# Scattering weighted expert rows onto the residual in place of a combining stage

### What is the reference?

```python
def _L0_ffn_ref(x, gate_kernel, w0_kernel, w1_kernel, wo_kernel):
    ...
    gate_logits = jnp.einsum('bsd,de->bse', x, gate_kernel)
    top_k_weights, top_k_indices = jax.lax.top_k(gate_logits, TOP_K)
    top_k_weights = jax.nn.softmax(top_k_weights.astype(jnp.float32), axis=-1).astype(x.dtype)
    one_hot = jax.nn.one_hot(top_k_indices, NUM_EXPERTS, dtype=x.dtype)
    combine = jnp.einsum('bsk,bske->bse', top_k_weights, one_hot)
    h0 = jnp.einsum('bsd,edm->bsem', x, w0_kernel)
    h1 = jnp.einsum('bsd,edm->bsem', x, w1_kernel)
    inter = jax.nn.silu(h0) * h1
    return jnp.einsum('bse,bsem,emd->bsd', combine, inter, wo_kernel)
...
x = L0_attn_hidden_states                                    # 8 x 256 x 256, f32
x = x + _L0_attn_ref(_layernorm(x, axis=-1), ...)
x = x + _L0_ffn_ref(_layernorm(x, axis=-1), ...)
```

### What does the change do?

Attention stores each finished residual batch to the output from the SyncE queue. Routing stores the two weights of a token behind its normalised row, which grows from 256 to 258 columns, and makes a list of target tokens, where an empty row of a block gets an index past the last token. The expert stage picks a row's weight out of the two, scales the output row by it while it leaves PSUM, and its scatter adds in DRAM to the stored residual, with a bounds check that drops empty rows. The pair rows and the combining stage go; the loop of 39 blocks is written out, so indices are read in place and no longer copied by GpSimd.

```diff
@@ attention, SyncE @@
             if prepares(b, g):
                 move_q(turn_of(b, g) + 2, g % 2)
+            if g == 3 and b > 0:
+                store_residual(b - 1)
...
+        def store_residual(b):
+            sp.wait_ge(y_added, b + 1)
+            sp.dma_start(t["out"][b].rearrange("(t p) e -> p t e", p=P),
+                         x_all[:, b * TT:(b + 1) * TT, :]).then_inc(r["out_started"], 16)
...
+        store_residual(LAST)
@@ route @@
-            nc.scalar.dma_start(t["xn"].rearrange("(t p) e -> p t e", p=P)[:, tiles, :], xn[:, tiles, :]).then_inc(xn_out, 16)
+            nc.scalar.dma_start(t["xn"].rearrange("(t p) e -> p t e", p=P)[:, tiles, 0:EMB], xn[:, tiles, :]).then_inc(xn_out, 16)
...
+        act.wait_ge(weights_done, 1)
+        nc.scalar.dma_start(t["xn"].rearrange("(t p) e -> p t e", p=P)[:, :, EMB:ROW],
+                            r["weights"][:, :, :]).then_inc(weights_out, 16)
...
+        act.wait_ge(weights_out, 16)
...
-        nc.vector.tensor_copy(r["to_pair"][:, :], pair_of[:, 0, :])
+        spare = pair_of[:, 2, :]
+        nc.vector.tensor_scalar(spare, pair_of[:, 0, :], float(P), float(TOKENS), ALU.is_lt, ALU.mult)
+        nc.vector.tensor_scalar(r["choice"][:, :, 0], pair_of[:, 0, :], float(P + TOKENS), None, ALU.is_lt)
+        nc.vector.tensor_scalar(r["choice"][:, :, 1], pair_of[:, 0, :], float(P + TOKENS), None, ALU.is_ge)
...
+        wait_own(nc.vector.tensor_copy(pair_of[:, 1, :], r["from_token"][:, :]))
+
+        nc.vector.tensor_tensor(r["to_token"][:, :], pair_of[:, 1, :], spare, ALU.add)
@@ experts, VectorE @@
+        def x_lo(j):
             dve.wait_ge(xT_hi_done, j + 1)
+            if j > 0:
+                dve.wait_ge(weight_done, j)
+            if j >= RING:
+                dve.wait_ge(y_done, j - RING + 1)
+            dve.sem_inc(passed, 1)
+            nc.vector.tensor_tensor_reduce(both_weights[:, :], xs[:, j % RING, EMB:ROW], r["choice"][:, j, :], 1.0, 0.0,
+                                           ALU.mult, ALU.add, weight[:, j % RING:j % RING + 1]).then_inc(weight_done, 1)
+            nc.vector.tensor_tensor(xT_lo[:, j % RING, :], tx[:, 0:KT * P], xT_hi[:, j % RING, :].bitcast(F32),
...
-            nc.vector.tensor_copy(y[:, p, :], yb[:, 0:EMB]).then_inc(y_done, 1)
+            nc.vector.tensor_scalar(y[:, j % RING, :], yb[:, 0:EMB], weight[:, j % RING:j % RING + 1], None,
+                                    ALU.mult).then_inc(y_done, 1)
@@ experts, GpSimd @@
+        def gather(j):
+            if j >= RING:
                 pool.wait_ge(xT_ps, j - RING + 1)
+                pool.wait_ge(xT_lo_done, j - RING + 1)
             pool.indirect_dma_start(
+                out=xs[:, j % RING, :], out_offset=None, in_=t["xn"],
+                in_offset=bass.IndirectOffsetOnAxis(ap=r["from_token"][:, j:j + 1], axis=0)).then_inc(xs_in[j % RING], 16)
...
+        def scatter(j):
             pool.wait_ge(y_done, j + 1)
+            if j > 0:
+                pool.wait_ge(y_out[(j - 1) % RING], 16 * ((j - 1) // RING + 1))
             pool.indirect_dma_start(
+                out=t["out"].rearrange("b s e -> (b s) e"),
+                out_offset=bass.IndirectOffsetOnAxis(ap=r["to_token"][:, j:j + 1], axis=0),
+                in_=y[:, j % RING, :], in_offset=None, bounds_check=TOKENS - 1, oob_is_err=False,
+                compute_op=ALU.add).then_inc(y_out[j % RING], 16)
...
+        pool.wait_ge(r["out_started"], 16 * BATCH)
+        for j in range(BLOCKS):
+            if j + RING < BLOCKS:
+                gather(j + RING)
+            scatter(j)
@@ program @@
-    t["xn"] = nc.dram_tensor("xn_rows", [TOKENS, EMB], F32).ap()
-    t["y_pairs"] = nc.dram_tensor("y_pairs", [P + PAIRS_ALL, EMB], F32).ap()
+    t["xn"] = nc.dram_tensor("xn_rows", [TOKENS, ROW], F32).ap()
...
-        with ExitStack() as ctx:
-            combine(nc, ctx, t, x_all, r)
```

### Where does the old version spend its time?

One profiled execution on the slowest core, in us unless ns is written; L12 is line 12 of the kernel. 1 busy time (PEld: TensorE's weight loads), 2 busy tenths in 40 slices (PEclk: granted clock), 3 DMA queues, 4 the chain that ended last, 5 costly groups with the idle time before them and its releaser, 6 DMA issues. The chain is left out here.

```text
span 966.2 us, 19602 instructions
## 1 busy us (share of the span) xinstructions
PE 830.3 (86%) x5639; PEld 747.9 (77%) x5640; DVE 678.1 (70%) x2245; ACT 524.9 (54%) x1617; POOL 454.6 (47%) x770
## 2 busy tenths in 40 slices
PE   3499999999999999999999999955129999999970
PEld 3488899999999999999999999852017787878850
DVE  5698898898888989888888988867762222222215
ACT  2377767677777776776777776734412222222210
POOL 2254554555555555555545555426732444444420
PEclk8599999999999999999999999996659999999995
DMA  6556635435535535445255265216640111111107
GB/s 186 115 138 132 105 66 96 88 67 99 96 70 89 94 76 95 80 76 108 65 93 93 62 109 89 67 48 220 203 183 28 52 46 53 45 53 44 54 34 261
DMA packets 76167, 91.21 MB, mean 94 GB/s; under 512 B 8816, under 2 KB 68464, under 8 KB 75824
## 3 DMA queue, kind: packets, MB, share of 16 engines
q1 hardware_dynamic: 68048, 75.75, 36.8%
q0 software_dynamic: 3744, 10.23, 3.3%
q10 hardware_dynamic: 4288, 4.20, 1.3%
HBM read 30.50 MB, written 9.31 MB: 41 GB/s over the span
## 5 line engine op out<-in xcount | busy, mean ns | idle before, releaser
L883 POOL TENSOR_SCALAR probs<-exps,inv_sums 128x128 f32<-128x128 f32 x256 | 96.7, 378 | 293.6 <-DVE inv_sums L717 239.9
L385 PE MATMUL scores<-kT,qT 128*128 128x256 f32 x1024 | 172.0, 291 | 14.7 <-DMA qT<-q_split 12.6
L555 ACT ACTIVATE exps<-masked,neg_max 128x128 f32<-128x128 f32 x256 | 102.9, 402 | 127.3 <-DVE neg_max L710 123.3
L385 PEld LDWEIGHTS scores<-kT,qT 128*128 128x128 f32 x1024 | 141.2, 192 | 18.2 <-DMA qT<-q_split 15.8
L722 DVE TENSOR_TENSOR pT_lo<-probsT,pT_hi 128x384 fp32r<-128x384 f32 x256 | 141.1, 551 | 0.6 <-ACT pT_hi L563 0.6
L395 PE MATMUL probsT<-tables,probs 128*128 128x128 f32 x768 | 126.3, 273 | 2.4 <-POOL probs L884 2.3
L557 ACT ACTIVATE exps<-masked,neg_max 128x256 f32<-128x256 f32 x256 | 126.7, 495 | 0.0
L884 POOL TENSOR_SCALAR probs<-exps,inv_sums 128x256 f32<-128x256 f32 x256 | 122.6, 479 | 0.0
L563 ACT CAST pT_hi<-probsT 128x384 fp32r<-128x384 f32 x256 | 118.0, 461 | 0.7 <-PE probsT L395 0.7
L1445 DVE TENSOR_TENSOR gated<-h,act_h 128x512 f32<-128x512 f32 x39 | 27.0, 692 | 122.0 <-PE h L1350 122.0
L710 DVE CUSTOM_DVE_ANT_0 masked<-scores,tables 128x256 f32<-128x256 f32 x256 | 107.4, 419 | 0.3 <-issue 0.3
(11 more groups left out here) (170 smaller groups left out, 2232.9 us busy)
## 6 DMA issues: line engine op xcount, KB each, us to landing
qT<-q_split SPq DMA_DIRECT2D x256, 128.0 KB, 3.5
kT<-k_split SPq DMA_DIRECT2D x128, 128.0 KB, 3.8
experts_w_out<-w_in SPq DMA_DIRECT2D x16, 512.0 KB, 4.1
raw<-w_attn SPq DMA_DIRECT2D x20, 256.0 KB, 3.6
experts_w_out<-w_out SPq DMA_DIRECT2D x2, 2048.0 KB, 8.2
xn_rows<-experts_w_out ACTq DMA_DIRECT2D x4, 512.0 KB, 3.9
ya<-y_pairs SPq DMA_DIRECT2D x8, 256.0 KB, 7.0
ya<-y_pairs ACTq DMA_DIRECT2D x8, 256.0 KB, 8.7
```

Source lines behind the costliest of these rows:

```text
L385: mm = nc.tensor.matmul(ps[:, tt * SEQ:(tt + 1) * SEQ], qT[:, g % 2, h, tt * P:(tt + 1) * P], kT[:, g // HALF, form, g % HALF, :], start=( ...
L555: nc.scalar.activation(exps[:, s, 0:P], masked[:, s, 0:P], ACT.Exp, bias=neg_max[:, s, 0:1], scale=-1.0, accum_out=sums[:, s, 0:1])
L883: nc.gpsimd.tensor_scalar(probs[:, h, 0:P], exps[:, s, 0:P], inv_sums[:, s, 0:1], 1.0, ALU.mult, ALU.mult)
```

### How fast was the old version?

| | |
|---|---|
| time, median of 3 runs | 968.7 us (967.52 to 968.87) |
| the profiled execution | 968.02 us, span 966.2 us |
| TensorE matmul busy | 830.3 us, 86% of the span |
| VectorE, ScalarE, GpSimd busy | 678.1, 524.9, 454.6 us |
| DMA traffic | 91.21 MB |
| chain that ended last | 9 pieces from 945.25 us on: the loads of the combining stage, then 9.59 us of its VectorE work |

### Faster or slower?

Change in run time: -2.7%.

The changed kernel took 942.8 us (median of four runs, 940.88 to 943.14) against 968.6 us before: a ratio of 0.9732, with a 95% interval of 0.9715 to 0.9748. The prediction was 946 us in a range of 938 to 955. Its three terms missed by 5.5, 2.8 and 4.6 us, in directions that partly cancel.

A forecast was written before the change was run, and what follows sets the result against it. The prediction took TensorE to bound the expert loop, busy 188.31 of 193.00 us, with a tail behind it that computes little. Its sum was 968.7 - 26 + 4 - 1, or 946 us, range 938 to 955.

The forecast's parts named there:

- three terms: Whole kernel: 26 us go behind the expert loop, 4 us are added ahead of it, 1 us goes in the loop.
- The tail: Behind the expert loop: the kernel ends when the last scatter lands, near 940.5 us, which removes about 26 us.
- The loop: Expert loop: writing it out wins no more than the 4.7 us in which TensorE idles there, taken as 0 to 2.
- The additions ahead of the loop: Routing's short VectorE operations and second store cost 2 us; seven residual stores sharing the SyncE queue may add 2 us.
- The adding scatter: Expert stage: a scatter that adds takes 3 to 4 us to landing, where a plain one takes 2.4 us.
- The small work on VectorE: Expert loop: the per-block weight product and the scaling in place of a plain copy fit beside TensorE's work.
- The way to a slower kernel: Expert loop: adding scatters of 6.7 us set the turn, 39 blocks lose 1.5 us each, end near 1001 us; slower 0.09.

### Why the time came out near the forecast, and which steps failed

The measured gain is 25.8 us, 24.9 in the profiled spans. The main cause is the combining stage: from the meeting of all engines that closes the expert stage to the end, the kernel before spent 21.0 us (945.2 to 966.2) loading pair rows, adding and storing, and the changed kernel ends 0.1 us after that meeting. With only that stage taken out of the kernel before and the residual stored by attention, which leaves out the weighting and the adding, it took 947.8 us against 966.2 on the same chip. The second cause is the loop written out, 5.6 us: with that alone, 960.7 us against 966.2. The other stretches, with the stores, the operations in the routing and the longer scatters that were added, give back 1.6 us in the profiled spans.

- **The tail (forecast: 26 us go; measured: 20.5).** The failed step is that the kernel would end when its last scatter lands. The landing came as forecast: 6.9 us after the last output product was expected, and SyncE, which waits for the landings, moved on after 6.6. But the program ends 12.1 us after that product, because GpSimd's drain, its last record ahead of the meeting, goes on for 6.4 us behind the issue of its last indirect DMA. The kernel before has the same drain at the same place: from 937.4 us for 7.65 us, of which 6.4 lie behind the last issue. The forecast counted the wait from the last scatter (937.64) to the first load of the combining stage (945.31) among what goes; it stays, as the drain and not the landing sets it. With GpSimd made to wait for the landing ahead of the drain, the drain again took 6.44 us, from its new start.

- **The loop (forecast: 0 to 2 us go, at most 4.7; measured: 5.6).** The forecast took TensorE's idle time between 745 and 938 us, 4.7 us, as the bound of what the loop could win. That number is no such bound. About 2.4 us of it lie behind the last product (935.63 to 938) and 0.8 us ahead of it, where TensorE waits for ScalarE; both belong to the end. And in the loop the busy time hides a pause: the timeline of TensorE before shows two turns, the second of them with the loop's jump (its compare-and-branch starts at 754.3),

```profile
749.20 1.89 PE L1370 MATMUL yb<-experts_w_out,gT 128*128 x8
750.88 0.49 PE L1350 MATMUL h<-experts_w_hi,xsT_hi 128*128 x1
...
754.43 1.89 PE L1370 MATMUL yb<-experts_w_out,gT 128*128 x8
756.51 0.49 PE L1350 MATMUL h<-experts_w_hi,xsT_hi 128*128 x1 [0.19 <-issue]
```

  Between the starts of the output products and the next hidden product it is 1.68 us in the first turn and 2.08 in the second (1.56 where only the loop was written out, at 753.34 to 754.90). That is 0.40 us of pause, of which the profile books 0.19 as idle, since the recorded end of the output product in the first turn (749.20 + 1.89 = 751.09) lies 0.21 us past the start of the next matmul. Three turns of the rolled loop took 5.17 + 5.61 + 5.28 = 16.06 us, three of the written-out one 15.56; eleven passes of 0.50 us make 5.5, as the run with only the loop written out has it. The Trainium skill, page "Perfetto Trace Analysis", section "Tensor Engine Instruction (MATMUL, LD_WEIGHTS)", says that the profiler estimates a matmul's end from its size. The trace agrees: 0.21 us of this pause are booked as busy.

- **The additions ahead of the loop (forecast: 4 us; measured: 1.2).** The term was mis-sized. The residual stores of 256 KB were to delay the query transfers by 2 us. TensorE waited 13.3 us for queries with them, against 12.6 before; but the kernel with only the loop written out, which has no such stores, waited 13.4, and the three other kernels with the stores 12.8 to 13.7, so no delay is seen. Of the 1.0 us by which attention's meeting comes later, 0.6 lie behind its last addition to the residual (0.9 us from that addition to the meeting before, 1.5 after, and 1.5 again with only the combining stage taken out), where the last store is now issued; the forecast priced seven stores and not this eighth one. The other 0.4 us is within what the kernels differ by, as that addition starts between 645.8 and 647.5 us in the six. Routing took 0.4 us more than before (69.3 to 69.7). In all it varies more than that, from 67.4 to 69.3 us in the three kernels with the old routing and from 68.5 to 69.7 in the three with the new. But from the first operation on the list of pairs to the meeting it is 1.9 us in each of the first three and 2.2 to 2.3 in the others, so the short operations cost about 0.4 us; a price of the second store is not seen.

- **The adding scatter (forecast: 3 to 4 us to landing, hidden).** Right in the median and in the loop. It took 3.8 us in the median, ten of 39 waited for the one before, 26.1 us in all, and up to 5.6 us went by to a landing, more than a turn of 5.2. The kernel has three buffers for the results, and TensorE waited for nothing between 745 and 929 us that the profile shows; fewer buffers were not run. With a scatter that overwrites in place of adding the turns kept their 5.2 us and the kernel took 941.2 us, a ratio to before of 0.9745 against 0.9732. In the traces the addition costs 1.0 us behind the last output product (12.1 us to the end with it, 11.1 without), since the last scatter starts 1.1 us behind its result in place of 0.8, waiting for the one before, and takes 0.6 us longer to issue. The way to a slower kernel, scatters that set the turn, did not occur; the 1001 us given for it leaves out the other two terms, +4 and -1, and with them is 1004.

- **The small work on VectorE (forecast: it fits).** Right: in the loop VectorE is busy 59.8 of 184.0 us and TensorE 183.5.

In sum, the forecast was -26 + 4 - 1 = -23 us and the measured terms are -20.5 + 1.2 - 5.6 = -24.9. The forecast had the main cause and its size to about a fifth. That the sum came within 2 us of the spans is luck: 5.5 us too much on the tail stand against 4.6 too little on the loop and 2.8 too much on the additions.

### What carries over to other kernels?

When a stage is dropped, ask what the meeting of all engines ahead of it waited for: here that wait stayed and became the end of the kernel, a 6.4 us drain of GpSimd that the times to landing do not show. Measure what a rolled loop costs TensorE by the starts of the same operation in successive turns, and not by idle time: one turn in three stood out by 0.4 us in a loop that looked 98% busy. An addition that the last stage did over all rows could ride here in the scatters of a loop bound by TensorE, with a median landing of 3.8 us under a turn of 5.2 us and three buffers for the results; a kernel whose scatters land later than its turn was not run.

### What was not expected of the hardware?

- GpSimd's drain behind an indirect DMA lasted 6.4 us counted from the end of the issue, with a plain scatter (7.65 us from 937.4, issue over at 938.63) and with an adding one (8.21 us, issue over 1.77 us after its start), and 6.44 us from its start with the landing awaited first. At the ends of attention and of routing, where GpSimd had issued no indirect DMA, its drains took 0.9 and 2.4 us in the changed kernel, but ended about 0.1 us after its last operation. So the long drain goes with the indirect DMAs; that they cause it is not shown, as no run took them out of the expert stage. What GpSimd does in that time these runs do not show either, nor whether it grows with the number of indirect DMAs.
- Adding makes the issue of an indirect scatter on GpSimd longer: 1.59 us against 1.02 with the same bounds check and no addition. The profile counts these issues in GpSimd's busy time, 88.9 of 184.0 us in the loop, so for them issuing a DMA does count as busy.
- The jump of the rolled loop cost TensorE 0.4 us a pass, and the trace of the kernel before shows about half of it as the branch itself. By the line of the loop, on TensorE (duration in ns: least, median, longest):

```profile
L1313 PEldq COMPARE_BRANCH  x11: 83/215/244, 754.3 to 915.1; - x11
```

  On TensorE the one at 754.3 takes 0.244 us. Behind it TensorE loads the numbers of two experts before it can start the next hidden product: from 754.8 us on, 0.4 us after the output product started (754.43), where in the turn without a jump the loads begin at 749.1, 0.1 us before it (749.20). What fills the rest of that delay of about 0.5 us was not taken apart. The Trainium skill, page "Advanced Engine Details and Errata", section "Control Flow Timing", gives about 108 ns for a compare-and-branch. The trace differs: 215 ns in the median on TensorE, and 45, 56 and 45 on ScalarE, VectorE and GpSimd at the same line.
